# A GRU and mixture-of-experts kernel: the low part of the candidate's exact input from TensorE and ScalarE instead of GpSimd

## The diff under test

GpSimd no longer touches the candidate's exact input. Each half `c` (two rows, 256 columns) of it now has a bank of its own, 6 or 7. TensorE computes it in float32 there; ScalarE copies it with the bias, rounded, to `in_high` (items 5 and 9); TensorE adds minus `in_high` to the same bank through a matrix that is minus the identity (items 9 and 10); ScalarE copies what is left, with the bias, to `in_low` (items 11 and 15). The gates' exact pieces of R go to bank 6 and those of Z to bank 7, at other items than before. GpSimd makes the minus identity near the start.

```diff
-EXACT_CAND = {B + 2 * c: c for c in range(CHUNKS)}
-KEEP_CAND = {B + 3 + 2 * b: b for b in range(B)}
-EXACT_GATE = {2 * B + 2 * (gate * B + b): (gate, b) for gate in (R, Z) for b in range(B)}
-KEEP_GATE = {4 * B - 1 + 2 * (gate * B + b): (gate, b) for gate in (R, Z) for b in range(B)}
+GATE_PIECES = [(gate, b) for gate in (R, Z) for b in range(B)]
+EXACT_CAND = {4: 0, 5: 1}
+KEEP_HIGH = {5: 0, 9: 1}
+SUBTRACT_HIGH = {9: 0, 10: 1}
+KEEP_LOW = {11: 0, 15: 1}
+EXACT_GATE = dict(zip((12, 14, 15, 16, 18, 20, 22, 24), GATE_PIECES))
+KEEP_GATE = dict(zip((17, 19, 21, 23, 25, 27, 29, 31), GATE_PIECES))
...
-        exact_in = {R: banks[7], Z: banks[6], H: banks[6]}
+        exact_gate = {R: banks[6], Z: banks[7]}
+        exact_cand = [banks[6][:, 0:CN], banks[7][:, 0:CN]]
...
             def exact_cand_input(c):
-                pe.matmul(tokens(exact_in[H], c), gate_cols(w_in_sb, H), tokens(x_sb, c), start=True, stop=True).then_inc(exact_cand_done, 1)
+                pe.matmul(exact_cand[c], gate_cols(w_in_sb, H), tokens(x_sb, c), start=True, stop=True).then_inc(exact_cand_done, 1)
+
+            def subtract_high(c):
+                pe.wait_ge(cand_high, c + 1)
+                if c == 0:
+                    pe.wait_ge(ident_rounded, 2)
+                add(exact_cand[c], ident_minus[:, :], tokens(in_high, c)).then_inc(cand_rest, 1)
 
             def exact_gate_input(gate, b):
-                if gate == Z and b == 0:
-                    pe.wait_ge(cand_kept, B)
-                pe.matmul(row_tokens(exact_in[gate], b), gate_cols(w_in_sb, gate), row_tokens(x_sb, b), start=True, stop=True).then_inc(exact_gate_done, 1)
+                if b == 0:
+                    pe.wait_ge(cand_low, 1 if gate == R else CHUNKS)
+                pe.matmul(row_tokens(exact_gate[gate], b), gate_cols(w_in_sb, gate), row_tokens(x_sb, b), start=True, stop=True).then_inc(exact_gate_done, 1)
...
                 if closes_chunk(item - 3) and item > B + 2:
                     seed_cand(item - 3, True)
+                if item in EXACT_CAND:
+                    exact_cand_input(EXACT_CAND[item])
+                if item in SUBTRACT_HIGH:
+                    subtract_high(SUBTRACT_HIGH[item])
                 if item in EXACT_GATE:
                     exact_gate_input(*EXACT_GATE[item])
...
-                if item in EXACT_CAND:
-                    exact_cand_input(EXACT_CAND[item])
...
-            def keep_cand(b):
-                act.wait_ge(exact_cand_done, CHUNKS)
-                keep_row(H, b).then_inc(cand_kept, 1)
+            def keep_high(c):
+                act.wait_ge(exact_cand_done, c + 1)
+                act.activation(tokens(in_high, c), exact_cand[c], ACT.Identity, bias=bias_of(H)).then_inc(cand_high, 1)
+
+            def keep_low(c):
+                act.wait_ge(cand_rest, c + 1)
+                act.activation(tokens(in_low, c), exact_cand[c], ACT.Identity, bias=bias_of(H)).then_inc(cand_low, 1)
...
                     r_gate(item % B, r_of(item)).then_inc(r_done, 1)
-                    if item in KEEP_CAND:
-                        keep_cand(KEEP_CAND[item])
+                    if item in KEEP_HIGH:
+                        keep_high(KEEP_HIGH[item])
+                    if item in KEEP_LOW:
+                        keep_low(KEEP_LOW[item])
                     if item in KEEP_GATE:
                         keep_gate(*KEEP_GATE[item])
                     act.wait_ge(z_pre, swept(item))
...
             pool.tensor_copy(ident_round[:, :], ident_bf[:, :]).then_inc(ident_rounded, 1)
+            pool.tensor_scalar(ident_minus[:, :], ident_bf[:, :], -1.0, None, ALU.mult).then_inc(ident_rounded, 1)
...
-            for c in range(CHUNKS):
-                pool.wait_ge(cand_kept, (c + 1) * CB)
-                pool.tensor_copy(tokens(in_high, c), tokens(in_full[:, H, :], c)).then_inc(cand_high, 1)
-                pool.wait_ge(cand_high, c + 1)
-                pool.tensor_tensor(tokens(in_low, c), tokens(in_full[:, H, :], c), tokens(in_high, c).bitcast(F32), ALU.subtract).then_inc(cand_low, 1)
```

More of the change, by code:

```diff
@@ L102, in gru_moe_program @@
         ident_round = sb("ident_round", [P, P], F32R)
+        ident_minus = sb("ident_minus", [P, P], F32R)
         ident_bf = sb("ident_bf", [P, P], BF16)
@@ L108, in gru_moe_program @@
         table_out = sb("table_out", [P, 2])
-        in_full = sb("in_full", [P, GATES, N])
+        in_full = sb("in_full", [P, 2, N])
         in_high = sb("in_high", [P, N], F32R)
@@ L179, in gru_moe_program @@
         ones_filled, ident_made, diagonal_ready, w_rec_r_rounded, w_rec_z_rounded, w_rec_h_rounded, ident_rounded = sem("ones_filled"), sem("ident_made"), sem("diagonal_ready"), sem("w_rec_r_rounded"), sem("w_rec_z_rounded"), sem("w_rec_h_rounded"), sem("ident_rounded")
-        first_done, exact_cand_done, cand_kept, cand_high, cand_low = sem("first_done"), sem("exact_cand_done"), sem("cand_kept"), sem("cand_high"), sem("cand_low")
+        first_done, exact_cand_done, cand_high, cand_rest, cand_low = sem("first_done"), sem("exact_cand_done"), sem("cand_high"), sem("cand_rest"), sem("cand_low")
         exact_gate_done, gate_kept = sem("exact_gate_done"), sem("gate_kept")
@@ L380, in seed_cand @@
                 if full:
-                    pe.wait_ge(ident_rounded, 1)
                     pe.wait_ge(cand_low, chunk_of(item) + 1)
@@ L603, in refill @@
                     act.activation(gate_bank[gate][c], tokens(in_full[:, gate, :], c), ACT.Copy).then_inc(r_seeded if gate == R else z_seeded, 1)
-            def keep_row(gate, b):
-                return act.activation(row_tokens(in_full[:, gate, :], b), row_tokens(exact_in[gate], b), ACT.Identity, bias=bias_of(gate))
-            def keep_cand(b):
-                act.wait_ge(exact_cand_done, CHUNKS)
-                keep_row(H, b).then_inc(cand_kept, 1)
+            def keep_high(c):
[4 more added lines that the diff above has]
+                act.activation(tokens(in_low, c), exact_cand[c], ACT.Identity, bias=bias_of(H)).then_inc(cand_low, 1)
             def keep_gate(gate, b):
                 act.wait_ge(exact_gate_done, (gate + 1) * B)
-                keep_row(gate, b).then_inc(gate_kept, 1)
+                act.activation(row_tokens(in_full[:, gate, :], b), row_tokens(exact_gate[gate], b), ACT.Identity, bias=bias_of(gate)).then_inc(gate_kept, 1)
             act.wait_ge(w_in_loaded, 16)
```

## What the kernel has to compute

```python
# GRU over T = 128 steps (weights 128x128)
Xz = X @ Wxz.T + bxz ; Xr = X @ Wxr.T + bxr ; Xh = X @ Wxh.T + bxh
def step(H, (xz, xr, xh)):
    Z = sigmoid(xz + H @ Whz.T + bhz)
    R = sigmoid(xr + H @ Whr.T + bhr)
    H_tilda = tanh(xh + (R * H) @ Whh.T + bhh)
    H_new = Z * H + (1 - Z) * H_tilda
    Y = H_new @ Whq.T + bhq
x = x + Y
# mixture of experts: one shared expert, 8 routed ones, the best two of each token
out = x + (shared(x) + routed(x)) / 3
```

## Baseline

| what | value |
|---|---|
| time, median of 3 runs | 76.03 us (75.96 to 76.13) |
| the profiled execution | 76.08 us, span of its slowest core 74.2 us |
| spans of the eight cores | 72.9 to 74.2 us, granted TensorE clock 0.99 to 1.00 |
| busy in the span | PE 67.9 us, DVE 58.6 us, ACT 53.7 us, POOL 11.8 us |
| busy from 16 to 20 us (4 us of round sweeps) | DVE 4.00, PE 3.60, ACT 3.50, POOL 1.11 |
| busy from 40 to 44 us (4 us of full sweeps) | PE 4.00, ACT 4.00, DVE 3.78, POOL 0.00 |
| the candidate's exact input matmuls (L360) | 4 records, 1.3 us busy, from 7.7 to 9.5 us |
| GpSimd's rounding copies (L937) | at 11.98 us (0.61 us) and at 15.44 us (0.57 us) |
| GpSimd's subtractions (L939) | at 12.68 us (0.77 us) and at 16.09 us (0.79 us) |
| GpSimd between 1.93 us and 4.73 us | idle, until `w_in_sb` has landed |

### Profiler output for the unedited kernel

How to read it: one execution, slowest core, us unless ns; L and a number is a source line. 1 busy time by engine, 2 the same in 40 slices (tenths; PEclk the granted TensorE clock), 3 DMA queues, 4 the chain that set the end, 5 groups by cost and what they waited for, 6 DMA issues and landing times.

```text
span 74.2 us, 1876 instructions; the slowest of 8 cores (72.9 to 74.2 us)
## 1 busy us (share of the span) xinstructions
PE 67.9 (91%) x558; PEld 56.7 (76%) x558; DVE 58.6 (79%) x236; ACT 53.7 (72%) x229; POOL 11.8 (16%) x23
## 2 busy tenths in 40 slices
PE   5989899797999988999999999999999999999910
PEld 5975687575876646999999999999968888568800
DVE  0044999999999999999989999999982699987220
ACT  0728799797999999999999999999713793520000
POOL 6049304262000000000000000000008930000000
PEclk9999999999999999999999999999999999999999
DMA  0654910000000000000000000000000000000030
GB/s 0 176 198 100 409 47 0 0 9 0 0 9 0 0 0 0 0 0 0 4 0 9 4 0 0 0 0 0 9 0 4 0 0 0 0 0 0 17 104 29
DMA packets 1198, 2.10 MB, mean 28 GB/s; under 512 B 268, under 2 KB 1060, under 8 KB 1188
## 3 DMA queue, kind: packets, MB, share of 16 engines
q1 hardware_dynamic: 900, 1.74, 7.0%
q10 hardware_dynamic: 288, 0.24, 1.0%
HBM read 1.71 MB, written 0.26 MB: 27 GB/s over the span
## 4 chain that ended last, share of the span: by engine, by line
PE 60%; DVE 19%; issue 9%; DMA 5%; ACT 2%; DVEq 0%; ACTq 0%
PE bank L299 38%; PE bank L450 10%; DVE state_round L712 7%; DVE reset_round L704 6%; DMA w_in_sb<-w_in 5%; PE bank L502 5%; DVE update L708 4%; PE bank L496 3%; PE bank L489 1%; PE bank L360 1%; PE bank L461 1%; DVE x L717 1%; ACT cand L581 1%; DVE out_sb L822 1%; DVE state_full L712 0%
## 5 line engine op out<-in xcount | busy, mean ns | idle before, releaser
L299 PE MATMUL bank<-state_full,w_rec_sb 128*128 128x128 f32 x112 | 18.8, 290 | 0.2 <-DVE state_full L712 0.2
L708 DVE SCALAR_TENSOR_TENSOR update<-z_gate,cand 128x128 f32<-128x128 f32 x60 | 16.8, 282 | 1.4 <-ACT cand L581 1.1
L593 ACT ACTIVATE cand<-bank 128x128 f32<-128x128 f32 x56 | 16.0, 286 | 1.1 <-PE bank L299 0.8
L590 ACT ACTIVATE z_gate<-bank 128x128 f32<-128x128 f32 x56 | 16.0, 285 | 0.0
L299 PEld LDWEIGHTS bank<-state_full,w_rec_sb 128*128 128x128 f32 x112 | 14.6, 190 | 0.9 <-ACT bank L603 0.3
L712 DVE TENSOR_TENSOR_SCAN state_round<-z_gate,update 128x129 f16<-128x129 f32 x28 | 12.9, 462 | 0.0
L299 PE MATMUL bank<-state_round,w_rec_round 128*128 128x128 f16 x56 | 11.8, 220 | 1.0 <-DVE state_round L712 1.0
L712 DVE TENSOR_TENSOR_SCAN state_full<-z_gate,update 128x129 f32<-128x129 f32 x28 | 11.8, 420 | 0.0
L299 PE MATMUL bank<-x_round,w_in_round 128*128 128x256 f16 x42 | 11.2, 285 | 0.3 <-ACT w_in_round L573 0.3
L299 PE MATMUL bank<-reset_full,w_rec_sb 128*128 128x128 f32 x56 | 11.0, 279 | 0.0
L603 ACT ACTIVATE bank<-in_full 128x256 f32<-128x256 f32 x28 | 10.9, 390 | 0.0
(11 more groups left out here) (93 smaller groups left out, 102.0 us busy)
## 6 DMA issues: line engine op xcount, KB each, us to landing
moe_w<-w_moe SPq DMA_DIRECT2D x1, 968.0 KB
x_sb<-x_t SPq DMA_DIRECT2D x2, 128.0 KB, 3.7
out_t<-out_sb SPq DMA_DIRECT2D x2, 128.0 KB, 3.2
w_in_sb<-w_in ACTq DMA_DIRECT2D x1, 195.0 KB, 3.9
w_rec_sb<-w_rec SPq DMA_DIRECT2D x1, 192.0 KB, 3.9
small_sb<-small ACTq DMA_DIRECT2D x1, 34.5 KB, 4.0
sel_sb<-selectors SPq DMA_DIRECT2D x1, 24.0 KB
```

The costliest lines, as they stand in the source:

```text
L299: return pe.matmul(dst, lhs, rhs, start=start, stop=stop, skip_group_check=True)
L590: return act.activation(z_gate[:, b:b + count, 1:SLOT], by_row(bank_of(Z, b, count)), ACT.Sigmoid)
L593: return act.activation(row_tokens(cand, b, count), bank_of(H, b, count), ACT.Tanh)
L708: return dve.scalar_tensor_tensor(out=update[:, b:b + count, 1:SLOT], in0=z_gate[:, b:b + count, 1:SLOT], scalar=1.0, in1=by_row(row_token ...
```

## Expected

VectorE was taken to set the pace of the round sweeps, between 11 and 28 us. From 76.03 us, 1.2 us removed and 0.4 us added gave 75.2 us, range 74.75 to 75.75.

## On the chip

Faster: a run takes 1.0% less time than it did.

The changed kernel takes 75.27 us (median of 4 runs, 74.96 to 75.55) against 76.06 us beside it: a ratio of 0.9896, 95% interval 0.9855 to 0.9936, so 0.5 to 1.1 us faster. The profiled execution took 75.55 us, with spans of 72.3 to 73.8 us on the eight cores and granted TensorE clocks of 0.993 to 1.000. Ratios leave out executions in which some cores were markedly slower than in the kernel's others, while medians in us include them, so a ratio can differ from the quotient of the medians by some 0.3%.

The account below looks back on a forecast made before the run.

Parts of the forecast that it names:

- The main step: Round sweeps: GpSimd's two subtractions hold up VectorE's chain by gaps of 0.54 and 0.55 us; removing them saves 1.09 us.
- The rounding copies: Round sweeps: GpSimd's rounding copies slightly stretch the VectorE operations they overlap; removing them saves 0.1 us.
- The new work on TensorE and ScalarE: Four wider ScalarE copies, 0.1 to 0.4 us, and two 280 ns minus-identity matmuls, partly hidden by VectorE: 0.3 us added.
- The moved gate pieces: Gates' exact matmuls at new items in the round sweeps: the forecast lists no cost for them.
- The last copy at item 31: Last gate copy, now where ScalarE feeds the first full items: 0.1 us added.
- The second exact matmul of the candidate: Candidate's second matmul in the round sweeps only moves by one item: costs nothing.
- The sum: Whole kernel: 76.03 us less 1.2 us removed plus 0.4 us added gives 75.2 us.
- The rival: Round sweeps: ScalarE sets the pace at once, the 1.2 us are only slack, 0.4 us stay: 76.4 us; slower 0.06.

## Review

### Why the prediction was right, and where its terms were off

The prediction was 75.2 us, range 74.75 to 75.75; the kernel took 75.27 us. The main step, a hold-up on VectorE's path that goes with the subtractions, is shown by two runs. That the number came within 0.1 us is in part luck: several small terms were off, in both directions. All stretches below run between the starts of VectorE's scans, as medians of the eight cores.

**The main cause.** GpSimd's two subtractions held up VectorE's scans, and VectorE set the pace of the round sweeps. The prediction found it in two gaps of 0.54 and 0.55 us in the chain of waits and expected both to vanish with the subtractions. That held: the kernel before with nothing but the subtractions removed ran the round sweeps, from VectorE's first update to its first full scan, in 20.43 us instead of 21.48 us, 1.05 us less, and took 74.72 us; the chain stayed in VectorE, so no other engine took the gain back. The other way round, two such subtractions put beside the changed kernel, with their result read by nobody, lengthened the sweeps by 0.57 us and the time to 75.72 us, a ratio of 0.9995 (0.9966 to 1.0024) to the kernel before.

How the hold-up works can be read from the ends. A scan that started 0.11 us after a subtraction ended 0.28 us after the subtraction did and took 0.94 us instead of 0.41; a scan that had started 0.13 us before it took its usual 0.42 us; an update that started inside it took 0.60 us instead of 0.29 and ended 0.14 us behind its end. Four updates started with 0.21 to 0.46 us of a GpSimd instruction left, and all ended 0.14 or 0.15 us behind its end (slowest core of each kernel; 0.13 to 0.16 in all cores). If an update went on at a part of its rate meanwhile, the one with more time beside GpSimd would have less left to do behind it. So a VectorE instruction that starts second stands still until GpSimd's has ended. The Trainium skill's page "SBUF — State Buffer", section "SBUF: two separate sides", says of the port pair that the two engines share that it is "an exclusive lock, not a bandwidth split": of a VectorE instruction with two SBUF inputs and a GpSimd instruction that reads SBUF, the one that starts first has the pair for the whole instruction. For VectorE as the second the trace agrees, by the ends above. For GpSimd as the second no run shows a wait: two subtractions that started inside a scan, with 0.29 and 0.26 us of it left, took 0.81 and 0.78 us, against 0.77 and 0.79 in the kernel before with no scan running at their start.

**The rounding copies.** The prediction counted 0.1 us for them. An update beside one took 0.38 us instead of 0.26, and it too ended 0.14 us behind the copy's end. But no run removed the copies alone, and two kernels without the low part and with the gate pieces at the new items, one with the rounding copies and one without, both needed 4.46 us from the scan of item 9 to that of item 15. This term is not shown. Removed in all, as far as shown: 1.05 us against the 1.2 us predicted.

**The new work on TensorE and ScalarE.** The prediction priced the wider copies and the two minus-identity matmuls at 0.3 us. The copies did take 0.10 us more each, 471 and 478 ns, and the matmuls 363 ns each instead of the 280 taken. But leaving out both matmuls and both low copies shortened the stretch from the scan of item 9 to that of item 15 by only 0.08 us, from 4.54 to 4.46, and no other. The wide copy at item 5 may add to this up to 0.09 us between the scans of items 3 and 9, which no run shows by itself. The term was too high: most of this work stood beside the path.

**The moved gate pieces.** The prediction gave the gates' matmuls at items 12, 14, 15 and 16 no price at all. In the kernel before without subtractions, the gates' new items alone took the stretch from the scan of item 9 to that of item 15 from 4.35 to 4.46 us. This term of 0.11 us was missing. With the 0.08 us of the low part it makes up the whole way from 4.35 to the changed kernel's 4.54 us.

**The last copy at item 31.** It was priced at 0.1 us and costs 0.23 us: with the last copies moved to earlier items the full sweeps took 27.24 us instead of 27.43, and the stretch before them 0.72 instead of 0.76. ScalarE had no gap there. The direction was right; the price was under half of what it costs.

**The second exact matmul of the candidate.** The prediction said that its move by one item is worth nothing. With it back in its old place, the stretch from the scan of item 3 to that of item 9 took 4.74 us instead of 4.57. The move saves 0.17 us: in the new place the matmul overlaps ScalarE's wide copy, and VectorE waits 0.20 us for the candidate behind them with or without it, while in the old place ScalarE waits 0.27 us more behind it. That step missed.

**The sum.** From the kernel before without subtractions to the changed kernel, 0.44 us come back: 0.26 in the round sweeps (20.43 to 20.69) and 0.18 in the full ones. The prediction had 0.4 us, because terms that were too high and terms that were missing or too low cancelled; that is luck. Net, the sweeps are 0.61 us shorter, where the prediction had 0.8. The measured difference is 0.79 us with an interval of 0.5 to 1.1 us, so it meets the 0.8 by another 0.18 us that no run explains.

**The rival.** It held that ScalarE takes over the pace at once, the 1.2 us are only slack and the kernel slows to 76.4 us. With only the subtractions removed this did not happen: the chain stayed in VectorE, although TensorE was then busy for all 4.00 us from 12 to 16 us. With the gate pieces at their new items as well, the chain ran through TensorE from 10.7 to 16.9 us; so it was the moved gate pieces that brought TensorE onto the path, as in the changed kernel up to 17.3 us. Its pace there was 4.54 us for six items where VectorE with the hold-up had needed 4.84 and without it 4.35. The added work took back 0.19 us of that stretch's 0.49, no more.

### What to carry to other kernels

An instruction of GpSimd that looks free in its own row can stand in the chain of another engine: look for a VectorE instruction in its time whose duration is far above its group's, and for a long "issue" piece in the chain of waits behind it. Its price here was what was left of it when VectorE's next instruction with two SBUF inputs started, less some 0.14 us. So a shorter instruction, or one placed where VectorE waits anyway, should cost less; that was not tried. When such a hold-up goes, price also the pieces that had to move: here the moved pieces and the new work gave back 0.44 of 1.05 us, half of it by one 0.43 us copy placed where ScalarE had no gap. And take the pace setter from the chain, not from the busy share: TensorE showed 4.00 us busy of 4 both where the chain ran through it and where it did not.

### What the runs showed of the hardware that was not expected

- GpSimd's cost to VectorE depends on who starts first: the same subtraction, 0.77 to 0.82 us long, cost a scan 0.53 us, an update 0.31 us, and a scan already running nothing. An update that started second ended 0.14 or 0.15 us behind GpSimd's end, whether 0.21 or 0.46 us had been left.
- The held-up instruction shows as busy, not as waiting: the scan's row has 0.94 us of busy time and no idle time before it. From 16 to 20 us VectorE therefore showed 4.00 us busy of 4 while 0.53 us of that was standing still.
